# Attention sums moved from TensorE to GpSimd and VectorE, both normalisations moved to ScalarE

### Which function is being tuned?

```python
def _L0_xattn_ref(k, v, q, ssm_kernel, D, head_dim):
    ...
    kv = jnp.einsum('bhil,bhjl->bijhl', k_, v_)                       # 8 x 8 products per head
    kv_f = jnp.fft.rfft(kv, n=fft_size)
    kernel_f = jnp.fft.rfft(ssm_kernel, n=fft_size)
    y = jnp.fft.irfft(kv_f * kernel_f, n=fft_size)[..., :L]           # causal convolution along L
    out = y + kv * D[None, None, None, :, None]
    out = jnp.einsum('bijhl,bhil->bjhl', out, q_)                     # the sum over i: eight products
    ...
x = x + _L0_xattn_ref(ctx, ctx, _layernorm(x), ssm_kernel, D, 8)
x = x + _L0_ffn_ref(_layernorm(x), ...)                              # eight experts of two chosen, and a shared one
```

### Which lines change?

GpSimd now adds eight products to four for every block and no longer to two. VectorE has a new stage, `reduce`, that sums the four with `tensor_reduce`, in two calls per step; TensorE turns the sums with four transposes in place of 28 matmuls per head. The buffer `halves` holds one head in place of two. Both normalisations become ScalarE activations with scale and bias; the bias, minus mean times 1/deviation, is a new one-column VectorE instruction (`shift_of`), put where the normalisations stood. On ScalarE `norm_q` stands ahead of `backwards` and `high`, and `norm_x2` behind `high`.

```diff
--- before.py
+++ after.py
@@ -371,7 +371,6 @@
     HB = B // 2
     ROWS = LB * B
 
-    QUARTERED = [LB - 1]
     no = lambda pair, u: 2 * pair + u + 1
     with ExitStack() as c:
         sb = lambda n, sh, dt=F32: c.enter_context(nc.sbuf_tensor("a_" + n, sh, dt))
@@ -386,12 +385,14 @@
         kv = sb("kv", [P, 2, ROWS, NP])
         kv_hi, kv_lo = sb("kv_hi", [P, 2, ROWS, NP], F32R), sb("kv_lo", [P, 2, ROWS, NP], F32R)
         prods = sb("prods", [P, LB, B, HD, HD])
-        halves = sb("halves", [P, 2, LB, FULL, B * HD])
+        red = sb("red", [P, 2, LB, B * HD])
+        halves = sb("halves", [P, LB, FULL, B * HD])
         x2, xn = sb("x2", [P, 2, L]), sb("xn", [P, 2, L])
         xnT = sb("xnT", [P, 2, LB * P])
         xT = sb("xT", [P, 2, 2, LB * P], F16)
         stats, moments = sb("stats", [P, 2, 2, 6]), sb("moments", [P, 2, 2, 2])
         var_eps, rstd = sb("var_eps", [P, 2, 2, 1]), sb("rstd", [P, 2, 2, 1])
+        shift = sb("shift", [P, 2, 2, 1])
         power = sb("power", [P, 1])
         ps_y = [psum(f"ps_y{v}", [P, 2, 512]) for v in range(2)]
         ps_in = psum("ps_in", [P, LB * P])
@@ -405,7 +406,8 @@
         n_stats, n_moments, n_eps, n_rstd = (sem("n_" + n) for n in ("stats", "moments", "eps", "rstd"))
         c_rev_done, c_turned, q_turned, kext_done, qext_done = (sem(n) for n in ("c_rev", "c_turned", "q_turned", "kext", "qext"))
         kv_done, kv_hi_done, kv_lo_done = (sem(n) for n in ("kv", "kv_hi", "kv_lo"))
-        y_done, prods_done, halved, halves_done, summed = (sem(n) for n in ("y", "prods", "halved", "halves", "summed"))
+        y_done, prods_done, halves_done, red_done, summed = (sem(n) for n in ("y", "prods", "halves", "red", "summed"))
+        q_shift, n_shift = sem("q_shift"), sem("n_shift")
         x2_done, xn_done, xn_turned, xnT_done, xT_lo_done = (sem(n) for n in ("x2", "xn", "xn_turned", "xnT", "xT_lo"))
         logits_done, logits_kept = sem("logits"), sem("logits_kept")
         router = Router(nc, c, s, logits, slots, tops, tile_expert, ps_in, ps_sum)
@@ -522,21 +524,13 @@
                 def stage(pair, u):
 
                     h = 2 * pair + u
-                    if lbs[0] == 0:
-
-                        pool.wait_ge(summed, no(pair, u))
                     for lb in lbs:
+
+                        pool.wait_ge(red_done, LB * h + lb + 1 + LB)
                         pool.wait_ge(prods_done, LB * h + lb + 1 + LB + 2)
                         pr = prods[:, lb, :, :, :].rearrange("p b s j -> p s b j")
-                        half = halves[:, u, lb, :, :]
-                        add = pool.tensor_tensor(half.rearrange("p s (b j) -> p s b j", j=HD), pr[:, 0:FULL],
-                                                 pr[:, FULL:HD], ALU.add)
-                        if lb in QUARTERED:
-
-                            add.then_inc(halved, 1)
-                            pool.wait_ge(halved, len(QUARTERED) * h + QUARTERED.index(lb) + 1)
-                            add = pool.tensor_tensor(half[:, 0:FULL // 2], half[:, 0:FULL // 2], half[:, FULL // 2:FULL], ALU.add)
-                        add.then_inc(halves_done, 1)
+                        pool.tensor_tensor(halves[:, lb, :, :].rearrange("p s (b j) -> p s b j", j=HD), pr[:, 0:FULL],
+                                           pr[:, FULL:HD], ALU.add).then_inc(halves_done, 1)
                 return stage
 
             run_skewed(pool, H, [beside(pool, split.load), beside(pool, split.reduce),
@@ -600,17 +594,14 @@
                         mm.then_inc(y_done, 1)
                 return stage
 
-            def sum_terms(pair, u):
+            def turn_sums(pair, u):
 
                 h = 2 * pair + u
 
                 pe.wait_ge(x2_done, h + 2)
-                pe.wait_ge(halves_done, LB * (h + 1) + LB)
+                pe.wait_ge(red_done, LB * (h + 1) + 2 * LB)
                 for lb in range(LB):
-                    terms = FULL // 2 if lb in QUARTERED else FULL
-                    for k in range(terms):
-                        mm = pe.matmul(ps_sum[:, lb * P:(lb + 1) * P], halves[:, u, lb, k, :], ident[:, :],
-                                       start=(k == 0), stop=(k == terms - 1))
+                    mm = pe.transpose(ps_sum[:, lb * P:(lb + 1) * P], red[:, u, lb, :], ident[:, :])
                 mm.then_inc(summed, 1)
 
             def turn_normed(pair, u):
@@ -635,12 +626,14 @@
                 (turn_last_q if last else turn_q)(pair, u)
 
             run_skewed(pe, H, [(2, convolve((0, 1))), (0, turn_c), (6, turn_normed), (7, route_logits), (2, convolve((2, 3))),
-                               (1, q_stage), (3, sum_terms)])
+                               (1, q_stage), (3, turn_sums)])
             router.count(pe)
 
         @block.scalar
         def _(act):
             act.sem_inc(c_rev_done, 2)
+            act.sem_inc(q_done, 2)
+            act.sem_inc(xn_done, 2)
             act.sem_inc(kext_done, 2)
             act.sem_inc(qext_done, 2)
             act.sem_inc(xnT_done, 2)
@@ -652,6 +645,23 @@
                 act.activation(c_rev[:, u, :], bass.AP(whole.tensor, whole.offset, [whole.ap[0], [-1, L]]), ACT.Copy)\
                    .then_inc(c_rev_done, 1)
 
+            def norm_q(pair, u):
+                n = no(pair, u)
+                act.wait_ge(q_shift, n)
+
+                act.wait_ge(q_turned, n)
+                act.activation(qn[:, u, :], x_in[:, u, :], ACT.Identity, bias=shift[:, 0, u, :], scale=rstd[:, 0, u, :])\
+                   .then_inc(q_done, 1)
+
+            def norm_x2(pair, u):
+                n = no(pair, u)
+                act.wait_ge(n_shift, n)
+
+                act.wait_ge(xn_turned, n)
+                act.wait_ge(xn_stored[u], 16 * pair + 16)
+                act.activation(xn[:, u, :], x2[:, u, :], ACT.Identity, bias=shift[:, 1, u, :], scale=rstd[:, 1, u, :])\
+                   .then_inc(xn_done, 1)
+
             def high(pair, u):
                 n = no(pair, u)
 
@@ -687,17 +697,16 @@
                 act.wait_ge(xT_stored[u], 16 * pair + 16)
                 act.activation(xT[:, u, 0, :], ps_t[:, :], ACT.Copy, scale=X_SCALE).then_inc(xnT_done, 1)
 
-            run_skewed(act, H, [(0, backwards), (1, high), (0, extend_k), beside(act, split.high),
+            run_skewed(act, H, [(1, norm_q), (0, backwards), (1, high), (5, norm_x2), (0, extend_k), beside(act, split.high),
                                 (6, keep_turned), (1, extend_q)], peeled=5)
             router.exponents(act)
 
         @block.vector
         def _(dve):
             dve.sem_inc(kv_done, 2)
-            dve.sem_inc(q_done, 2)
             dve.sem_inc(prods_done, LB + 2)
+            dve.sem_inc(red_done, 2 * LB)
             dve.sem_inc(x2_done, 2)
-            dve.sem_inc(xn_done, 2)
             dve.sem_inc(xT_lo_done, 2)
             dve.sem_inc(logits_kept, 2)
 
@@ -737,22 +746,15 @@
                 dve.tensor_tensor(kv[:, u, :, FULL * HD:NP], ke[:, :, 0:FULL], ke[:, :, FULL:HD], ALU.mult)\
                    .then_inc(kv_done, 1)
 
-            def norm_q(pair, u):
-                n = no(pair, u)
-                dve.wait_ge(q_rstd, n)
-
-                dve.wait_ge(q_turned, n)
-                dve.tensor_scalar(qn[:, u, :], x_in[:, u, :], moments[:, 0, u, 0:1], rstd[:, 0, u, :],
-                                  ALU.subtract, ALU.mult).then_inc(q_done, 1)
-
-            def norm_x2(pair, u):
-                n = no(pair, u)
-                dve.wait_ge(n_rstd, n)
-
-                dve.wait_ge(xn_turned, n)
-                dve.wait_ge(xn_stored[u], 16 * pair + 16)
-                dve.tensor_scalar(xn[:, u, :], x2[:, u, :], moments[:, 1, u, 0:1], rstd[:, 1, u, :],
-                                  ALU.subtract, ALU.mult).then_inc(xn_done, 1)
+            def shift_of(which, rstd_done, user_done, shift_done):
+                def stage(pair, u):
+                    n = no(pair, u)
+                    dve.wait_ge(rstd_done, n)
+
+                    dve.wait_ge(user_done, n)
+                    dve.scalar_tensor_tensor(shift[:, which, u, :], moments[:, which, u, 0:1], -1.0, rstd[:, which, u, :],
+                                             ALU.mult, ALU.mult).then_inc(shift_done, 1)
+                return stage
 
             def low_turned(pair, u):
                 dve.wait_ge(xnT_done, no(pair, u) + 2)
@@ -795,9 +797,21 @@
                                           qat(0, [[1, FULL]]), ALU.mult).then_inc(prods_done, 1)
                 return stage
 
+            def reduce(lbs):
+                def stage(pair, u):
+
+                    h = 2 * pair + u
+                    dve.wait_ge(summed, h + 1)
+                    for lb in lbs:
+                        dve.wait_ge(halves_done, LB * h + lb + 1 + LB)
+                        dve.tensor_reduce(red[:, u, lb, :], halves[:, lb, :, :].rearrange("p s c -> p c s"), AX.X, ALU.add)\
+                           .then_inc(red_done, 1)
+                return stage
+
```

(5 more changed lines are left out.)

### Where does the old version spend its time?

How to read it: one execution, slowest core, us unless ns; L and a number is a source line. 1 busy time by engine, 2 the same in 40 slices (tenths; PEclk the granted TensorE clock), 3 DMA queues, 4 the chain that set the end, 5 groups by cost and what they waited for, 6 DMA issues and landing times. The chain is left out here.

```text
span 1600.7 us, 31862 instructions
## 1 busy us (share of the span) xinstructions
PE 1349.1 (84%) x9052; PEld 1004.4 (63%) x9053; DVE 1063.9 (66%) x2140; ACT 561.9 (35%) x989; POOL 666.3 (42%) x566
## 2 busy tenths in 40 slices
PE   1666788898888894379999998799999999997897
PEld 1666788898888894245555554466666666664454
DVE  2887899899999894566776666344444444443687
ACT  2122233333333321133343343244444444443222
POOL 3766699889999992123333332000000000000563
PEclk9787899899998997589999999899999999999899
DMA  4233456556565552445555655222222222222997
GB/s 142 84 116 85 120 151 168 140 159 169 139 165 155 156 138 91 141 151 193 192 192 194 192 195 173 67 84 87 79 85 85 79 87 84 79 88 74 304 319 246
DMA packets 110212, 225.78 MB, mean 141 GB/s; under 512 B 13664, under 2 KB 13664, under 8 KB 110176
## 3 DMA queue, kind: packets, MB, share of 16 engines
q1 hardware_dynamic: 94016, 170.16, 35.6%
q0 software_dynamic: 16160, 55.19, 10.2%
HBM read 130.76 MB, written 94.54 MB: 141 GB/s over the span
## 5 line engine op out<-in xcount | busy, mean ns | idle before, releaser
L598 PE MATMUL a_ps_y<-a_kv_hi,a_toep_hi 128*128 128x288 f32 x640 | 217.4, 340 | 102.1 <-DVE a_prods L794 52.9
L994 POOL DMA_INDIRECT l_g<-y_sorted,slots x64 | 64.3, 1005 | 526.8 <-POOLq L823 485.8
L1015 PE MATMUL e_ps_gu<-gu_hi,e_xT 128*128 x1152 | 282.3, 314 | 0.0
L598 PE MATMUL a_ps_y<-a_kv_lo,a_toep_hi 128*128 128x288 f32 x640 | 209.5, 327 | 0.0
L598 PEld LDWEIGHTS a_ps_y<-a_kv_hi,a_toep_hi 128*128 128x128 f32 x640 | 140.8, 220 | 109.5 <-issue 97.3
L598 PE MATMUL a_ps_y<-a_kv_hi,a_toep_lo 128*128 128x288 f32 x640 | 209.0, 326 | 0.0
L1015 PE MATMUL s_ps_gu<-shared_gu_hi,s_xT 128*128 128x352 f16 x768 | 190.5, 317 | 11.0 <-DMA s_xT<-xT_rows 11.0
L532 POOL TENSOR_TENSOR a_halves<-a_prods 128x512 f32<-128x512 f32 x128 | 185.7, 1464 | 11.3 <-DVE a_prods L794 9.9
L1015 PE MATMUL e_ps_gu<-gu_lo,e_xT 128*128 x576 | 180.6, 314 | 0.0
L518 POOL TENSOR_TENSOR a_kv_lo<-a_kv,a_kv_hi 128x2304 fp32r<-128x2304 f32 x32 | 164.3, 5135 | 22.0 <-ACT a_kv_hi L660 20.5
L1122 DVE SCALAR_TENSOR_TENSOR e_hid<-e_ps_gu,scales,e_gated 128x352 f32<-128x352 f32 x72 | 42.1, 584 | 172.2 <-PE e_ps_gu L1015 172.2
(11 more groups left out here) (182 smaller groups left out, 2744.6 us busy)
## 6 DMA issues: line engine op xcount, KB each, us to landing
x_sorted<-a_zero SPq DMA_DIRECT2D x72, 256.0 KB, 5.8
e_x<-x_sorted SPq DMA_DIRECT2D x72, 256.0 KB, 2.7
y_sorted<-e_y SPq DMA_DIRECT2D x72, 256.0 KB, 2.0
a_c_in<-in_ctx SPq DMA_DIRECT2D x32, 256.0 KB, 6.7
a_x_in<-in_x SPq DMA_DIRECT2D x32, 256.0 KB, 6.5
a_toep_hi<-kpad SPq DMA_DIRECT2D x32, 256.0 KB, 5.4
a_toep_lo<-kpad SPq DMA_DIRECT2D x32, 256.0 KB, 7.0
a_x_again<-in_x SPq DMA_DIRECT2D x32, 256.0 KB, 3.5
```

What stands on the lines that cost most here:

```text
L598: mm = pe.matmul(out, w[:, u, t], m[:, u, r, :].rearrange("p b n -> p (b n)"), start=(ib == 0 and k == 0), stop=(ib == lb and k == 2))
L994: pool.indirect_dma_start(out=g[:, m % SL, k, :], out_offset=None, in_=y_dram[:, :], in_offset=bass.IndirectOffsetOnAxis(ap=slots[:, k, t: ...
L1015: mm = pe.matmul(out, xT[:, x_slot(w), a, kb, :], b[:, bass.ds(e, 1), kb, k * F:(k + 1) * F].rearrange("p a f -> p (a f)"), start=(kb == 0 ...
```

### What were the times without the change?

| what | value |
|---|---|
| median of three runs | 1597.39 us (1596.3 to 1599.96) |
| the profiled execution's span | 1600.7 us |
| busy over the span: TensorE / VectorE / ScalarE / GpSimd | 1349.1 / 1063.9 / 561.9 / 666.3 us |
| 40 to 80 us: busy TensorE / VectorE / ScalarE / GpSimd, granted clock of TensorE | 27.82 / 32.43 / 7.98 / 28.10 us, 0.74 |
| 360 to 400 us: the same | 33.62 / 38.42 / 12.85 / 36.93 us, 0.96 |
| 1200 to 1600 us: the same | 372.59 / 208.55 / 161.42 / 64.34 us, 0.97 |

### Faster or slower?

The kernel now needs 16.9% more time.

The changed kernel takes 1865.68 us (median of four runs, 1862.58 to 1868.19) against 1597.14 us before: 1.1687 times as long, 95% interval 1.1663 to 1.1711, or 268.5 us more. The profiled execution's span is 1861.0 us, TensorE's mean granted clock in it 0.839 (before 0.929).

The account below looks back on a forecast made before the run. ScalarE's order, with `norm_q` waiting for VectorE's shift, was to stretch a step from 16.62 to 22.5 us; about 22 steps losing 6 to 7 us and ten losing 4 to 6 make about 200: 1800 us, 1745 to 1870 in 8 of 10.

Parts of the forecast that it names:

- The main cause, as forecast: ScalarE's order in the attention loop: `norm_q`, ahead of `backwards` and `high`, waits for VectorE's shift; together about 200 us lost.
- The shift was put at 10.5 us of the step: VectorE: products to end of weighing about 6.7 us, reductions 1.3, x and statistics 2.46, then the shift is there.
- a pair of reductions: VectorE, ahead of the shift: two reductions of 512 elements, about 0.65 us each, adding 1.3 us.
- Two chains behind the shift: ScalarE passes, high part, GpSimd's low part, halves, reduction end at 22.5 us; TensorE's turning and later blocks near 22 us.
- a lower clock: TensorE: a clock as in the stretch from 40 to 80 us (0.74) would lengthen its chain; no size given.
- 22.5 us for the step: Attention loop: VectorE's step ends after the last reduction, 22.5 us in place of 16.62.
- a loss of 6 to 7 us per step: Attention loop: about 22 steps were each to lose 6 to 7 us.
- one of 0.65: VectorE, end of the step: one last reduction of 0.65 us behind the two additions to halves.
- 4 to 6: Attention loop: the ten first steps, which split weights too, were each to lose 4 to 6 us.
- by work alone the change is good: VectorE loses both normalisations (4.05 us), gains four reductions of about 0.65 us: about 1.5 us less; GpSimd, TensorE lose work too.
- The rival that the prediction named: ScalarE runs ahead, the shift holds nobody: 1.5 us off for 32 heads, near 1550 us; faster by over 0.2%: chance 0.05.

### Why was the prediction right, and where its sum was short?

**The main cause, as forecast.** The change was forecast to cost about 200 us because `norm_q` was put ahead of `backwards` and `high` on ScalarE, where it waits for a shift that VectorE forms late in the step. It cost 268.5 us, 1865.68 against 1597.14, and that place is the main cause: with `norm_q` put behind `high` and all else as changed, the kernel took 1661.18 us, 204.5 less. With the normalisations moved in that order and the old sums kept it took 1797.17, 200 more than before. In the trace ScalarE waits 12.3 us in each step for the shift, and the products that `high` needs lie finished meanwhile. The Trainium skill, in "TensorE: Matmul & The Clock Gate", section "Architectural detail: the array is 16× 32×32, not 1× 128×128", calls ScalarE's and VectorE's queues strict first in, first out; the trace agrees, with `high` at 535.10 though its input was ready near 526.8.

**The shift was put at 10.5 us of the step: 9.7 measured** (524.18 to 533.86 in the changed kernel). Two errors partly cancel: a pair of reductions takes 1.93 us and not 1.3, but the products take 2.5 us and not 4.07. Before, they begin while an addition of GpSimd still runs (to 431.04, where the products begin at 429.93); in the changed kernel GpSimd has its additions behind it by then (at 523.39) and waits for the next `high`.

**Two chains behind the shift, one over GpSimd and one over TensorE, were both to end near 22 us.** Both are real. With `backwards` moved ahead of `norm_q`, which frees TensorE, the step still took 22.9 us (the kernel 1771.65), held by the high part, GpSimd's low part and halves, and the reductions.

**Where the sum was short: it left the clock out.** It named a lower clock as something that would lengthen TensorE's chain, and then added 22.5 us for the step as if it did not; a loss of 6 to 7 us per step, against the 5.9 of that sum, leaves about 1 us for it. The step measured 26.4. In each step TensorE waits 11.8 us for `backwards`; in that wait the granted clock falls to 0.50, 1.2 GHz, and TensorE's two later blocks, with the turning before them, take 11.57 us. With 72 more matmuls in that wait the clock stays at 2.4 GHz, the same work takes 7.5 us and a step 23.9. So about 2.5 of the missing 3.9 us are the clock. Most of the rest is the end of the step: two reductions stand there behind the last weighing, 1.92 us from the first's start to the end in the kernel with the wait filled, where one of 0.65 had been counted. Over the 23 later steps 9.7 us are lost in each (223 us together), where 6 to 7 were forecast; over the first eight 4.8 in each (38 us), where 4 to 6 were. This is why the time lies only 4 us inside the upper end of the range: the clock alone is some 58 us (2.5 in 23 steps) that the sum does not hold, and that the range covered them all the same is partly luck.

**Also wrong: "by work alone the change is good".** 1.5 us per head were to be gained on VectorE, which loses two normalisations and gains four reductions. With the order mended twice, `norm_q` behind `high` and the later reduction behind the shifts, VectorE is busy for 232.31 of 240 us and the kernel still takes 1628.90 us, 1.0203 times the time before. Three terms of that balance were off. A reduction of 512 elements to 128 takes 1.04 us there where 0.65 had been taken from an addition of that size. The shift was taken as free, and takes 1.29 us on average: it stands where the normalisation stood and, like it, ends only with GpSimd's low part (476.8 and 476.7 in one step). And the products fell by about 1.5 us, which was not foreseen. In 240 us and about 14 heads, reductions and shifts take 87.8 us (55.2 and 32.6) where the normalisations took 52.9; the products give back 21.4 (59.1 to 37.7). Much of this is waiting for GpSimd inside VectorE's instructions and not work: in the changed kernel, where GpSimd stands still for half the time, VectorE was busy for 14.8 us per head (134.75 us in 240, at 26.4 a step), less than the 15.7 of before, and with the order mended twice for 16.9.

**What the order on VectorE costs.** The reduction of the later blocks stands between the weighing of the early ones and the addition of x, and that addition releases the queue that loads the next Toeplitz matrix. Moving it behind the shifts, with `norm_q` already behind `high`, took the time from 1661.18 to 1628.90 us. So of the 268.5 us, 204.5 go with the place of `norm_q`, 32.3 with the place of this reduction, and 31.8 stay. The prediction did not see this second loop; in the changed kernel it hides behind the first, and TensorE does not wait for the matrix there from 320 to 560 us.

**The rival that the prediction named**, that ScalarE runs far enough ahead for the shift to hold nobody, with 1550 us, did not come about: ScalarE waits for the shift in every step. Its 1550 us were not reached by the better orders either; the best of them took 1628.90 us. Whether another order gets below the time before is open.

### What carries over to other kernels?

Where an engine takes its list in order, read a moved stage by what it waits for and by what stands behind it: draw the ring from the moved stage back to itself through every engine, and let the longest ring price the step, before any work is summed up. Where the ring leaves TensorE waiting, price the work behind the wait at the lower clock as well; here, behind a wait of 11.8 us in each step, that cost 2.5 us per step. And a small instruction that takes the place of a large one can inherit its wait; its own length says little.

### What did the runs show of the hardware?

- A `scalar_tensor_tensor` of one column on VectorE takes about 0.15 us (median 159 ns in the changed kernel, where GpSimd stands still at that point of the step), but two of them took 2.54 us in the kernel with the order mended twice, when GpSimd's subtraction ran beside them, and ended within 0.1 us of its end. The Trainium skill, in "SBUF — State Buffer", section "Summary: rules for kernel authors", says that where a VectorE instruction has two SBUF inputs and a GpSimd instruction reads SBUF, the one that issues second waits until the first has finished; the trace agrees (474.27 to 476.81, GpSimd's end at 476.72). So does a `scalar_tensor_tensor` of 512 columns in the kernel with `backwards` alone moved: it took 4.39 us, from 463.93 to 468.32, where it took 0.68 in the changed kernel, and GpSimd's subtraction ended at 467.77.
- The product of 2048 elements with both inputs in SBUF took 3.27 us on average in the kernel before and 2.28 us in the changed one. In one step of the kernel before it began at 429.93, 1.1 us before an addition of GpSimd ended (431.04), and itself ended 2.2 us after that; in the changed kernel no addition of GpSimd ran as it began.
- TensorE's granted clock was 1.00 when its wait of 11.8 us began, 0.50 for most of it, and still 0.50 from 508.53 to 517 with TensorE at work again. The kernel before, where TensorE's longest wait in a step was 2.1 us on average and 2.9 at most (for the Toeplitz matrix), kept a mean of 0.94 from 320 to 560 us, the changed one 0.69.
